# A new order of a delta-rule layer's front, with the first half of its small-product evacuations on ScalarE

## What was changed

The weights and constants of the layer are loaded earlier. Ten of the sixteen turns are put ahead of the last part of the feed-forward layer. The norms are taken tile by tile, with a power on GpSimd; the gates, the decay products and the row products are worked out in two halves of eight tiles, the first half between the projection's tiles. The pick is a fused operation for each pair of banks. The last eight picks stand between the rows of the first inverse. Beta is folded into the inverse, and the weight of the RMS norm into the output weights, in place of two full-size products on GpSimd. The decay products are copied by ScalarE and multiplied by GpSimd during the recurrence. In the first half of the stage of small products ScalarE takes all evacuations. The core of the diff:

```diff
@@ SyncE
-            if stop >= 2:
+            if stop == 2:
                 sp.wait_ge(ffn_add, NT)
             if stop >= 3:
+                sp.wait_ge(w_ok, 2)
+                sp.wait_ge(st_mm, 2 * NU_ATT)
...
@@ GpSimd
-                pool.tensor_tensor(g, g, rms_w.unsqueeze(1).broadcast_to([P, NT * NH, DH]), ALU.mult).then_inc(gate_ok, 1)
-                pool.tensor_tensor(heads(v_tok), heads(v_tok), by_head(small[5].rearrange("p t h -> p (t h)")), ALU.mult).then_inc(vb_ok, 1)
+                rows = w_out.rearrange("p c n -> p (c n)")
+                pool.tensor_scalar(rows, rows, rms_col, None, ALU.mult).then_inc(gate_ok, 1)
+                for t in range(NT):
+                    pool.wait_ge(ss_ok, t + 1)
+                    pool.tensor_tensor(rnorm[:, t, :], ssum[:, t, :], minus_half[:, 0:1].broadcast_to([P, 2 * NH]), ALU.pow).then_inc(nrm_ok, 1)
+                for half in range(2):
+                    pool.wait_ge(gt_mm, NT // 2 * (half + 1))
+                    pool.wait_ge(gd_ok, half + 1)
+                    scale_heads(1, half).then_inc(qg_ok, 1)
+                    pool.wait_ge(gk_ok, half + 1)
+                    scale_heads(0, half).then_inc(kd_ok, 1)
...
+                    if n < NT:
+                        p = p_blk[:, NH * n:NH * n + NH]
+                        pool.tensor_tensor(p[:, :, 0], p[:, :, 0], p[:, :, 1], ALU.mult).then_inc(pp_ok, 1)
@@ ScalarE
+                for n in range(8):
+                    half, ig = divmod(n, 4)
+                    act.wait_ge(dt_mm, n + 1)
+                    act.copy(p_blk[:, rows_of(half), 0, 4 * ig:4 * ig + 4],
+                             ps[:, n % 2, :].rearrange("p (i c) -> p c i", i=4)).then_inc(dt_out, 1)
...
-                        take_uw(act, t)
+                        take_uw(act, t, 0)
+                        if t < NT // 2:
+                            take_uw(act, t, 1)
...
+                        for par in range(2) if i < NT // 2 else ():
+                            src = ps[:, 6 + i % 2, 0:256].rearrange("p (a b x) -> p a b x", a=2, b=B)[:, :, :, DH * par:DH * par + DH]
+                            ins = act.copy(wq_t5[:, i, :, par, :, DH * (1 - par):DH * (1 - par) + DH], src)
@@ TensorE
+                    if b == B and stop >= 3:
+                        for j in range(10):
+                            turn(2, j)
...
+                        for pair in range(2):
+                            if i:
+                                pe.wait_ge(g_out, 2 * (i - 1) + pair + 1)
...
+                    if t == 9:
+                        pe.wait_ge(gd_ok, 2)
+                        turn_products(0)
+                turn_products(1)
                 for n in range(8):
+                    half = n // 4
                     if n >= 2:
                         pe.wait_ge(dt_out, n - 1)
+                    turn_rows(decay[:, half].rearrange("p i u j -> p (u j) i"), n, n % 2).then_inc(dt_mm, 1)
@@ VectorE, in the projection's loop
+                    if t == 7:
+                        gate_sums(0)
+                    if t == 9:
+                        gate_chain(0)
+                    if t == 13:
+                        gate_units(0)
+                        decay_rows(0, 1, 6)
+                    if t == 14:
+                        decay_rows(0, 6, DH)
+                        gate_products(0)
+                    if t:
+                        unit_length(t - 1)
@@ VectorE, after it
+                dve.wait_ge(c_mm, NT)
+                decayed_betas(0)
+                pick(0)
+                gate_chain(1)
+                for t in range(1, 8):
+                    pick(t)
+                    if t == 3:
+                        gate_units(1)
+                    if t in (4, 5, 6):
+                        decay_rows(1, 5 * t - 19, min(5 * t - 14, DH))
+                    if t == 6:
+                        gate_products(1)
+                row_products(0)
                 for i in range(1, DH):
                     inverse_row(0, i)
+                    if i % 2 and i < DH:
+                        pick(8 + i // 2)
                 dve.wait_ge(gd_ok, 1)
                 decayed_keys(0)
+                decayed_betas(1)
+                for n in (1, 3):
+                    take_inverse(dve, n)
+                row_products(1)
...
-                    if t < NT:
-                        take_uw(dve, t)
+                    if NT // 2 <= t < NT:
+                        take_uw(dve, t, 1)
```

More of the change, by code:

```diff
@@ L149, in build @@
         vgk, _ = view(2 * R, [2, 2 * R])
[L150 to L153, removed]
+        decay, _ = view(6 * R, [2, DH, 8, DH])
+        t_prod = [view(v, [R // 2])[0] for v in (4 * R, 6 * R)]
+        sq, _ = view(7 * R, [2 * D])
+        k_f, at = view(5 * R, [2, 2, P])
         kq_one, at = view(at, [2, 2, 2, 2, P])
-        pick_dve, at = view(at, [4, 8, DH])
         pick_act, at = view(at, [2, 4, 8, DH])
+        assert at <= 6 * R, at
         t_blk, _ = view(5 * R, [NT * NH, 2, DH])
@@ L410, in part_keys, with half_products, gu_bank, tiles_of @@
             ins.then_inc(kt_ok[half], 1)
-        def half_products(half):
-            return ps[:, 2:6, 0:256].rearrange("p r (e i) -> p r e i", e=8)[:, :, :, DH * half:DH * half + DH]
+        def half_products(pair, half):
+            return ps[:, 2 + 2 * pair:4 + 2 * pair, 0:256].rearrange("p r (e i) -> p r e i", e=8)[:, :, :, DH * half:DH * half + DH]
+        def gu_bank(n):
+            return (6, 7, 6, 7, 6, 7, 2, 3)[n]
+        def tiles_of(half):
+            return slice(NT // 2 * half, NT // 2 * (half + 1))
+        def rows_of(half):
+            return slice(P * half, P * half + P)
         def out_tile(n):
@@ L459, in turn_bank @@
         def turn_bank(stage, j):
-            return ((2, 3), (2, 3), (3, 7), (3, 7))[stage][j % 2]
+            return ((2, 3), (2, 3), (2, 3), (3, 7))[stage][j % 2]
         def unit_cols(u):
@@ L945, in _, with gate_exps, gate_alpha @@
                              ps[:, turn_bank(2, j), 0:FC * P].rearrange("p (c t s) -> p c t s", c=FC, t=8)).then_inc(tp_out, 1)
+                z, u, alpha, be = small[0], small[1], small[2], small[3]
+                act.wait_ge(d_w3, 96)
+                def gate_exps(half):
+                    s = tiles_of(half)
+                    act.wait_ge(dve_ab, 2 * half + 1)
+                    if half == 0:
+                        act.activation(a_exp, a_exp, ACT.Exp)
+                    act.activation(u[:, s], z[:, s], ACT.Abs).then_inc(act_ab, 1)
+                    act.wait_ge(act_ab, 2 * half + 1)
+                    act.activation(u[:, s], u[:, s], ACT.Exp, scale=-1.0)
+                    act.activation(be[:, s], ab[:, s, NH:2 * NH], ACT.Exp, scale=-1.0).then_inc(act_ab, 1)
+                def gate_alpha(half):
+                    s = tiles_of(half)
+                    act.wait_ge(dve_ab, 2 * half + 2)
+                    act.activation(alpha[:, s], alpha[:, s], ACT.Exp, scale=-1.0).then_inc(alpha_ok, 1)
                 for t in range(NT):
@@ L949, in _, with gates_back @@
                     act.copy(kq_tok[:, :, t, :], ps[:, s0, :].rearrange("p (w n) -> p w n", w=2))
+                    act.copy(ab[:, t, :], ps[:, s0 + 2, 0:2 * NH])
                     act.copy(v_tok[:, t, :], ps[:, s0 + 1, 0:D])
                     act.activation(gate[:, t, :], ps[:, s0 + 1, D:2 * D], ACT.Silu).then_inc(c_out, 1)
[L952 to L964, removed]
+                    if t == 8:
+                        gate_exps(0)
+                    if t == 10:
+                        gate_alpha(0)
+                def gates_back(half):
+                    act.wait_ge(gd_mm, half + 1)
+                    ins = act.copy(gd[:, :, rows_of(half)], ps[:, 7, 0:2 * P].rearrange("p (a n) -> p a n", a=2))
+                    if half:
+                        ins = act.copy(gf.rearrange("p a c u -> p (a c u)"), ps[:, 7, 2 * P:4 * P])
+                    ins.then_inc(gd_ok, 1)
                 for t in range(NT + 1):
@@ L1009, in _ @@
                     ins.then_inc(cb_act, 1)
+                    act.wait_ge(pp_ok, t + 1)
+                    p = p_blk[:, NH * t:NH * t + NH]
+                    for par in (1, 0):
+                        ins = act.activation(p[:, :, par], p[:, :, 0], ACT.Copy, scale=half_mask[:, par:par + 1])
+                    ins.then_inc(pm_ok, 1)
                 for t in range(NT):
@@ L1259, in _, with gate_rows @@
             if stop >= 3:
-                pe.wait_ge(d_w3, 96)
-                pe.wait_ge(f2_out, NT)
-                for j in range(NT):
+                def gate_rows(half):
+                    bank = (3, 6)[half]
+                    pe.wait_ge(alpha_ok, half + 1)
+                    for i, v in enumerate((2, 5)):
+                        mm = pe.transpose(ps[:, bank, i * P:(i + 1) * P], small[v][:, tiles_of(half), :].rearrange("p t h -> p (t h)"), ident[:, :])
+                    mm.then_inc(su_mm, 1)
+                for j in range(10, NT):
```

(151 more changed lines are left out.)

213 lines of the change are left out of this document (63 added, 150 removed).

## The program it belongs to

```python
q, k, v = (x @ W for W in (Wq, Wk, Wv))            # heads of 16
q = l2norm(q) / sqrt(16); k = l2norm(k)
alpha = exp(-exp(A_log) * softplus(x @ Walpha + dt_bias)); beta = sigmoid(x @ Wbeta)
def step(state, q_t, k_t, v_t, a_t, b_t):
    state = a_t * state
    delta = b_t * (v_t - state @ k_t)
    state = state + outer(delta, k_t)
    return state, state @ q_t
out = out * rsqrt(mean(out * out) + 1e-6) * rms_w
return (out * silu(x @ Wgate)) @ Wout
```

## Where the time went without the edit

| what | value |
|---|---|
| median of three runs | 1480.69 us (1479.67 to 1483.04) |
| the profiled execution's own time | 1484.04 us |
| its span | 1482.2 us |
| TensorE busy | 1163.8 us (79%) |
| VectorE busy | 806.2 us (54%) |
| ScalarE busy | 500.3 us (34%) |
| GpSimd busy | 285.7 us (19%) |
| granted TensorE clock, mean | 0.819 |

### One profiled run, no edit

One profiled execution on the slowest core, in us unless ns is written; L12 is line 12 of the kernel. 1 busy time (PEld: TensorE's weight loads), 2 busy tenths in 40 slices (PEclk: granted clock), 3 DMA queues, 4 the chain that ended last, 5 costly groups with the idle time before them and its releaser, 6 DMA issues.

```text
span 1482.2 us, 33951 instructions
## 1 busy us (share of the span) xinstructions
PE 1163.8 (79%) x14742; PEld 725.2 (49%) x14742; DVE 806.2 (54%) x1671; ACT 500.3 (34%) x829; POOL 285.7 (19%) x375
## 2 busy tenths in 40 slices
PE   8798999898899999799275074655667469999992
PEld 5563223222222366644143064544455369999991
DVE  4277997798897022425878985566446411212112
ACT  2315777676677622034351021211112111111110
POOL 3314002746312120100401002122101310000004
PEclk9999999999999999889555555555557679999996
DMA  8953002002000020100000000000000289888853
GB/s 303 237 157 122 27 28 62 20 28 62 26 28 24 30 82 0 47 1 0 0 3 1 0 4 2 5 5 5 4 4 4 95 299 356 310 309 291 313 204 117
DMA packets 73928, 133.96 MB, mean 90 GB/s; under 512 B 9428, under 2 KB 50964, under 8 KB 67892
## 3 DMA queue, kind: packets, MB, share of 16 engines
q1 hardware_dynamic: 71492, 124.58, 25.5%
q0 software_dynamic: 2288, 7.21, 1.5%
HBM read 107.60 MB, written 24.12 MB: 89 GB/s over the span
## 4 chain that ended last, share of the span: by engine, by line
PE 63%; DVE 17%; issue 7%; POOL 6%; DMA 3%; ACT 3%; SPq 1%; POOLq 0%; DVEq 0%; ACTq 0%
PE ps L1497 11%; PE ps L1173 6%; PE ps L1186 6%; PE ps L1508 5%; PE ps L1114 5%; PE ps L1273 4%; PE ps L1236 4%; PE ps L1247 4%; DVE arena L1737 3%; PE ps L1126 3%; PE ps L1396 2%; PE ps L1428 2%; DVE arena L1739 2%; DVE arena L1550 1%; PE ps L1366 1%
## 5 line engine op out<-in xcount | busy, mean ns | idle before, releaser
L1550 DVE TENSOR_REDUCE arena<-ps 128x1 f32<-128x512 f32 x512 | 327.2, 684 | 58.8 <-PE ps L1114 56.4
L899 ACT ACTIVATE arena<-ps 128x1024 f32<-128x1024 f32 x256 | 247.9, 1021 | 75.0 <-PE ps L1173 74.8
L1497 PE MATMUL ps<-arena 128*128 128x128 f32 x1472 | 170.3, 276 | 2.1 <-issue 1.6
L1497 PEld LDWEIGHTS ps<-arena 128*128 128x128 f32 x1472 | 169.8, 194 | 4.0 <-issue 2.0
L1186 PE MATMUL ps<-arena 128*32 128x512 f32 x1024 | 138.5, 613 | 0.6 <-ACT arena L899 0.6
L1173 PE MATMUL ps<-arena 98*128 98x512 bf16 (+1 forms) x512 | 136.9, 388 | 0.8 <-ACT arena L899 0.5
L1908 DVE TENSOR_TENSOR arena<-ps,arena 128x256 f32<-128x256 f32 x92 | 39.1, 425 | 165.3 <-ACT arena L1041 165.3
L1114 PE MATMUL ps<-arena 64*128 64x512 bf16 (+2 forms) x512 | 118.0, 394 | 9.5 <-DMA arena<-q_rest 5.7
L1114 PEld LDWEIGHTS ps<-arena 64*128 64x128 bf16 (+2 forms) x512 | 29.0, 93 | 160.7 <-DVE arena L1550 132.4
L1041 ACT ACTIVATE arena<-ps 128x256 f32<-128x256 f32 x92 | 35.2, 383 | 207.8 <-PE ps L1497 207.8
L661 POOL TENSOR_TENSOR rstd<-var_eps,minus_half 128x1 f32<-128x1 f32 x64 | 38.6, 603 | 246.3 <-DVE var_eps L1536 246.3
(11 more groups left out here) (231 smaller groups left out, 1617.2 us busy)
## 6 DMA issues: line engine op xcount, KB each, us to landing
arena<-in_ew SPq DMA_DIRECT2D x23, 2048.0 KB, 8.3
arena<-in_ew SPq DMA_DIRECT2D x23, 1024.0 KB, 11.1
arena<-in_x_t SPq DMA_DIRECT2D x4, 2048.0 KB, 14.7
q_main<-arena SPq DMA_DIRECT2D x8, 512.0 KB, 6.2
arena<-q_main SPq DMA_DIRECT2D x8, 512.0 KB, 6.9
av_dram<-arena SPq DMA_DIRECT2D x16, 256.0 KB, 2.0
xs_dram<-arena POOLq DMA_DIRECT2D x1, 2944.0 KB, 13.3
ys_dram<-arena SPq DMA_DIRECT2D x23, 128.0 KB, 10.3
```

Of the source, the lines that this page charges most:

```text
L899: act.activation(prob[:, n % 2, 2 * g:2 * g + 2, :], ps[:, 2 * g:2 * g + 2, :], ACT.Exp, scale=DH ** -0.5).then_inc(exp_out, 1)
L1497: mm = pe.matmul(ps[:, m, (2 * half + i) * ET:(2 * half + i + 1) * ET], ew1[:, slot, c, col:col + P], xst[:, t % 2, c, :], start=(c == 0), ...
L1550: dve.tensor_reduce(mxq[:, m % 2, half, qt, c:c + 1], ps[:, bank, :], AX.X, ALU.max).then_inc(max_out, 1)
```

## Expected

VectorE, mostly as last link of a chain, was taken to set the delta-rule front's time. Loads 8.5, the path from projection to first small product 34 and evacuations 5 summed to 47.5 us saved: 1433 us, 8 in 10 between 1414 and 1450.

## Timing with the edit

The edit saved 2.4% of the run time.

| | before | after |
|---|---|---|
| median | 1481.71 us (4 runs) | 1443.82 us (4 runs, 1442.1 to 1451.49) |
| ratio to before | 1 | 0.9755, 95% interval 0.9718 to 0.9793 |
| span of the profiled execution | 1482.2 us | 1440.3 us |
| VectorE busy | 806.2 us | 775.8 us |
| ScalarE busy | 500.3 us | 528.9 us |

The account below looks back on a forecast made before the run.

Parts of the forecast that it names:

- The loads: After the feed-forward layer: issuing the layer's weight and constant loads ahead takes 8.5 us off the path.
- The work under the projection: Delta-rule front: unit lengths, half the gate chain and half the decay disappear under the projection; first pick 8 us after it.
- From the first pick on: Up to first small product: gates 7, picks 24, row products 8, inverse 48, GpSimd holds 7, turns, decay and inverse 21 us.
- GpSimd's half-size scalings: Delta-rule front: four stay, about 3.6 us each; two expected to hold VectorE, counted as 7 us.
- The hold by GpSimd's two full-size products: Delta-rule front: GpSimd's two full-size multiplies hold VectorE's SBUF-only products, 8.1 and about 6 us; both go.
- All evacuations of the first half on ScalarE: Stage of small products: second inverse on VectorE sets the first half, ScalarE's doubled evacuations stay hidden, VectorE gains about 5 us.
- The strongest way to slower: Gram loop: pair hand-over in lock-step, about 7 us a tile instead of 3.3, adds some 59 us; slower 0.03.

## Looking back

### Why the prediction was right, and what it had wrong

The change made the kernel 37.9 us faster, and the main cause is a shorter chain of VectorE between the first pick and the first small product: 134.4 us before, 96.9 us after, with the first pick at the same moment in both profiles (724.2 and 724.6 us). A pick takes the wanted half of a tile's Gram products out of PSUM. By the two traces, the picks ahead of the first inverse with the work between them and that inverse took 99.5 us together and take 72.7; the products and evacuations between the two took 24.2 us (790.8 to 815.0) and take 10.1 (754.7 to 764.8); what stands between the inverse and the first small product rose from 10.7 to 14.1.

The largest part that a run isolates is the fused pick: with the old pick put back alone the kernel took 1456.8 us, 13.0 more. Of the two holds by GpSimd's full-size products, the second, about 6 us, lay in this chain too; the two went together in a run, and the kernel before took 12.4 us less without them. Putting the last picks between the rows of the inverse brought little: with all picks ahead of it the kernel took 1448.3 us, 4.5 more, which is not clear of the noise. The products and evacuations became shorter since the decay products are copied by ScalarE, beta comes in one operation for each half, and the second half of the row products has moved behind the inverse; this part is read from the two traces and was not isolated by a run.

The prediction gave 47.5 us; the profile, in the same terms:

- **The loads, 8.5 us expected.** The projection starts 13.0 us earlier; of this some 3 us can be the difference between executions. With late loads alone restored TensorE waited 6.0 us again and the kernel took 1446.3 us, 2.5 more, which is not clear of the noise. Even so the projection began 5.6 us earlier there than in the kernel before. That points to the ten turns ahead of the last part of the feed-forward layer, for which the prediction had put nothing; no run isolates them.
- **The work under the projection, the step that failed.** It was said that the unit lengths, half the gate chain and half the decay disappear under the projection, and that the first pick follows 8 us after it; no term stood for a longer projection, which took 64.0 us before. So 72 us were expected from the projection's start to the first pick, and it was 100.2: the projection took 80.0 us and the first pick came 20.1 us after it. Most of this is an operation that the sum did not price: a power of 128x32 on GpSimd for each tile, 5.41 us each, sixteen in a row, for which VectorE idled 37.7 us. With a multiply of the same shape in its place the kernel took 1421.0 us, 22.8 less, and the same stretch 80.4 us. So the powers make 19.8 of the missing 28.2 us. The other 8.4 stay without them: ScalarE's exponentials of the gates stand between two evacuations of the projection and wait for VectorE, and TensorE waits for them (3.5 us), so that moving half the gate chain there was not free either. The last decay rows and unit lengths still stood behind the projection in that run; how the rest divides was not isolated. The only power in the trace of the kernel before, of 128x1, took 0.60 us; it gives no bound for 32 columns.
- **From the first pick on, about 115 us expected, 96.9 measured.** The second gate chain took 7.2 us (7 expected), the eight picks ahead of the inverse with the decay work between them 23.0 (24), the row products 10.1 (8), the first inverse with its picks 42.5 (48), the work behind it 14.1 (21). Of GpSimd's half-size scalings, for which 7 us were set, one held VectorE, 3.6 us at 745.7 and inside the 23.0, not two. So this part was sized too high, and it made up for much of the step before.
- **The hold by GpSimd's two full-size products** was right as a mechanism: the kernel before took 12.4 us less with the two cut to 128x16, where 14 were read from the chain. The Trainium skill, "SBUF — State Buffer", section "Who interferes with whom", has the rule: a VectorE instruction with two SBUF inputs and a GpSimd instruction that reads SBUF exclude each other, and the first to issue keeps the port to its end. The traces agree in both directions for products: two VectorE products that take 0.8 us took 8.5 under GpSimd's product at 704 us in the kernel before, and in the changed kernel GpSimd's two scalings at 809.6 us, begun just behind the start of a VectorE product of 2.3 us, took 9.3 us where one alone takes 3.7. They do not agree for the powers, though these read SBUF too: VectorE's product of 128x512, with two SBUF inputs, took 0.68 us in the middle of a power of 5.41 us and 0.69 with the multiply in its place. There the measurement decides: the powers delayed VectorE by the wait for their results, and not by the port.
- **All evacuations of the first half on ScalarE, 5 us expected.** The stretch from the first small product to the turn of the second inverse became 2.7 us shorter, although 5 us of row products moved into it. With the evacuations split again the kernel took 1451.4 us, 7.5 more; the intervals overlap, but the profile has 0.29 + 0.20 + 0.40 us of evacuations a tile back on the chain, 7 us in eight tiles. The mechanism was as told: the second inverse on VectorE sets this half, and ScalarE, 11 us busy in its first 41, has room.
- **The strongest way to slower**, a Gram loop in which TensorE and the picks wait for each other at 7 us a tile, did not come: with all picks ahead of the inverse, a tile took 2.8 us where VectorE did nothing else.

The time fell into the range, 10.8 us above its centre, and that was luck in part: the step under the projection missed by 28.2 us, while the part from the first pick on had been sized 18 us too high and the projection began 4.5 us earlier than reckoned, which gave most of it back.

### What to carry to other kernels

When work is moved "under" another stage, sum it for each engine that gets it, with the duration of that very shape: sixteen small operations on an otherwise idle engine became the chain. A hand-over in the middle of an operation pair (VectorE, ScalarE, VectorE) cost its full length, 2.45 us, on the engine that set the time, and not only that engine's busy part; one fused operation behind the other engine's took 1.13. What stands behind a long serial stage may cost as much as what stands ahead of it: the picks between the inverse's rows brought some 5 us by the profile where 13 had been reckoned, because the turns they pushed behind the inverse came onto the chain.

### What was not expected of the hardware

A power on GpSimd was far longer with more columns: 0.60 us for 128x1 and 5.41 us for 128x32, while a product of 128x32 took 0.24 to 0.34 us in the same place. An estimate from these two sizes is 0.155 us a column ((5.41 - 0.60) / 31); no size between them was run.
